# Cross attention with a routed feed-forward: value products of 16 heads in one visit, and two operations padded to all rows or columns of the array

**Profiler page.** One profiled execution on the slowest core, in us unless ns is written; L12 is line 12 of the kernel. 1 busy time (PEld: TensorE's weight loads), 2 busy tenths in 40 slices (PEclk: granted clock), 3 DMA queues, 4 the chain that ended last, 5 costly groups with the idle time before them and its releaser, 6 DMA issues.

```text
span 1594.5 us, 39584 instructions
## 1 busy us (share of the span) xinstructions
PE 1506.3 (94%) x15438; PEld 1210.1 (76%) x15438; DVE 1188.9 (75%) x2880; ACT 891.7 (56%) x1450; POOL 424.2 (27%) x600
## 2 busy tenths in 40 slices
PE   6899999999999999999999999879999999999998
PEld 5677777777778777878877787757777777777776
DVE  4787788767887788778777877667777777777775
ACT  4567666666667667767776777543342423333332
POOL 3223222222223223222322232112323232222221
PEclk9999999999999999999999999999999999999999
DMA  7466545554566556645654665402221212121221
GB/s 185 120 174 164 156 126 154 150 152 135 141 161 160 153 137 162 170 135 154 162 155 133 157 167 145 117 30 70 66 68 54 80 54 80 54 80 54 70 64 40
DMA packets 150480, 190.89 MB, mean 120 GB/s; under 512 B 17631, under 2 KB 101146, under 8 KB 150298
## 3 DMA queue, kind: packets, MB, share of 16 engines
q1 hardware_dynamic: 150298, 188.38, 43.1%
HBM read 53.01 MB, written 33.55 MB: 54 GB/s over the span
## 4 chain that ended last, share of the span: by engine, by line
PE 89%; DVE 5%; issue 3%; ACT 2%; DMA 1%; SPq 0%; ACTq 0%
PE s_ps L1195 12%; PE st_ps L1213 12%; PE pp_ps L1075 11%; PE pv_ps L1023 9%; PE s_ps L980 8%; PE pp_ps L1048 7%; PE st_ps L1008 7%; PE pp_ps L1083 5%; PE pp_ps L1069 4%; PE pv_ps L1031 3%; PE t_ps L999 3%; DVE negmax L729 2%; PE pp_ps L1161 2%; PE s_ps L1202 2%; ACT pT L636 1%
## 5 line engine op out<-in xcount | busy, mean ns | idle before, releaser
L729 DVE TENSOR_REDUCE negmax<-s_ps 128x8 f32<-128x1024 f32 x256 | 312.4, 1221 | 90.7 <-PE s_ps L980 83.4
L585 ACT ACTIVATE pT<-st_ps 128x1024 f32<-128x1024 f32 x256 | 262.7, 1026 | 101.9 <-PE st_ps L1008 101.8
L1213 PE MATMUL st_ps<-w_hi,q_packed 128*128 128x256 f32 x1024 | 213.2, 294 | 0.7 <-DVE q_packed L840 0.7
L1195 PE MATMUL s_ps<-k_packed,w_hi 128*128 128x512 f32 x512 | 172.8, 419 | 18.4 <-ACT pT L636 18.4
L1023 PE MATMUL pv_ps<-pT,v 128*32 128x128 f32 x4096 | 166.5, 278 | 24.8 <-DVE attn L742 12.5
L456 POOL TENSOR_TENSOR q_parts<-q,q_parts 128x1024 bf16<-128x1024 f32 x32 | 68.3, 2134 | 446.0 <-ACT q_parts L579 446.0
L980 PE MATMUL s_ps<-k_packed,q_packed 96*128 96x128 bf16 x2048 | 158.7, 221 | 18.4 <-issue 13.7
L1213 PEld LDWEIGHTS st_ps<-w_hi,q_packed 128*128 128x128 f32 x1024 | 168.4, 189 | 9.8 <-issue 6.4
L628 ACT ACTIVATE offhotT<-pv_ps 96x512 bf16<-96x512 bf16 x31 | 18.4, 592 | 253.1 <-PE pv_ps L1182 253.1
L1008 PE MATMUL st_ps<-q_packed,k_packed 98*128 98x128 bf16 x2048 | 158.9, 221 | 0.2 <-DMA q_packed<-negmaxT 0.2
L980 PEld LDWEIGHTS s_ps<-k_packed,q_packed 96*128 96x128 bf16 x2048 | 124.1, 98 | 44.3 <-issue 29.0
(11 more groups left out here) (179 smaller groups left out, 3511.7 us busy)
## 6 DMA issues: line engine op xcount, KB each, us to landing
q_packed<-q_parts SPq DMA_DIRECT2D x192, 256.0 KB, 3.8
k_packed<-k_parts SPq DMA_DIRECT2D x192, 256.0 KB, 4.4
xin<-in_x_dram SPq DMA_DIRECT2D x32, 512.0 KB, 3.8
cin<-in_ctx_dram SPq DMA_DIRECT2D x32, 512.0 KB, 3.9
x_scratch<-xb SPq DMA_DIRECT2D x32, 512.0 KB, 4.3
xin<-x_scratch SPq DMA_DIRECT2D x32, 512.0 KB, 4.6
out_dram<-xb SPq DMA_DIRECT2D x32, 512.0 KB, 3.2
q_packed<-negmaxT SPq DMA_DIRECT2D x128, 8.0 KB
```

The costliest lines, as they stand in the source:

```text
L585: a.activation(pT[u % 2][:], st_ps[:], ACT.Exp, scale=DH ** -0.5).then_inc(s_exp, 1)
L729: v.tensor_reduce(own, s_ps[:].rearrange("p (h s) -> p h s", s=P), AX_X, ALU.max, negate=True).then_inc(s_red, 1)
L1195: t.matmul(h_ps[m % 2], w[:, c, e, :].bitcast(F32R), x[n % 2][:, c, :].bitcast(F32R), start=(k == 0 and c == 0), stop=False)
L1213: t.matmul(o, h[n % 2][:, m, tok].bitcast(F32R), w[:, m, :].bitcast(F32R), start=(m == 0 and k == 0), stop=False)
```

**Starting point.**

- median of three runs: 1589.47 us (1589.0 to 1594.07)
- profiled execution: 1596.52 us, its span 1594.5 us
- TensorE matmul busy: 1506.3 us, 94%
- TensorE weight loads busy: 1210.1 us, 76%
- VectorE busy: 1188.9 us, 75%
- ScalarE busy: 891.7 us, 56%
- GpSimd busy: 424.2 us, 27%
- granted TensorE clock: 0.993
- chain that ended last: PE 89%, DVE 5%, issue 3%, ACT 2%, DMA 1%
- value products (L1023): 4096 matmuls, 166.5 us busy, 278 ns each
- DMA of packed keys, issue to landing: 4.4 us

**Computes.**

```python
def xattn(q, k, v):                       # per batch
    wq, wk, wv = q @ wq_w.T + wq_b, k @ wk_w.T + wk_b, v @ wv_w.T + wv_b
    probs = softmax(einsum('bthd,bshd->bhts', wq, wk) / 4)
    return einsum('bhts,bshd->bthd', probs, wv).reshape(b, t, d) @ wo_w.T + wo_b
def ffn(x):
    top1 = argmax(x @ Wg.T)
    xhat = layernorm(x)
    for e in range(8):
        h = gelu((xhat * ln_scale[e] + ln_bias[e]) @ W1[e] + b1[e])
        y += (top1 == e) * (h @ W2[e] + b2[e])
    return y
x = x + xattn(layernorm(x), ctx, ctx)
x = x + ffn(layernorm(x))
```

**Modification.**

`values` is called once per batch, in the odd step, and runs all 16 heads. Its second eight wait for the exponentials of the same step's unit, where before they came a step later. The copy of the transposed values (`keep_pvT`) and its turn (`turn_pv`) move to the next even step; VectorE's `norm` stands ahead of `maxima` in every odd step. The turn of the maxima takes a 128-column tile of which columns 32 to 127 are zeros (set once), and writes 128 partitions of PSUM. The mask product takes 96 rows where it took 8; `far_sel` is zero in the others.

```diff
-        far_sel = sb("far_sel", [E, MC * EC, HID], BF16)
+        far_sel = sb("far_sel", [3 * EP, MC * EC, HID], BF16)
...
-        negmax_p = [sb(f"negmax_p{n}", [P, 2, HC, C], BF16) for n in range(2)]
+        negmax_wide = [sb(f"negmax_wide{n}", [P, P], BF16) for n in range(2)]
...
+        negmax_p = [wide[:, 0:2 * H].rearrange("p (i j m) -> p i j m", i=2, m=C) for wide in negmax_wide]
...
+        maxT_wide = t_ps[:, D:D + P // 2].bitcast(BF16)
...
             def keep_pvT(n, b):
-                act.wait_ge(s_pv, at(UNITS, n, C * (b + 1)))
+                act.wait_ge(s_pv, at(GB, n, b + 1))
...
             def exp(n, u):
-                wait(act, s_pv, at(UNITS, n, u - 1))
+                wait(act, s_pv, at(GB, n, u // C))
...
                     if done and u % 2 == 0:
                         keep_attn(*done)
-                    if done and u % 2 == 1:
-                        keep_pvT(*done)
+                    if u % 2 == 0 and turned_at(n, u + 1):
+                        keep_pvT(*turned_at(n, u + 1))
...
-                    if more2 and u == 5:
+                    if done and u % 2 == 1:
                         norm(*done)
                     if later(n, u, 3):
                         maxima(*later(n, u, 3))
-                    if done and u % 2 == 1 and not (more2 and u == 5):
-                        norm(*done)
...
-                t.transpose(maxT_ps, negmax_p[b % 2][:].rearrange("p i j m -> p (i j m)"), ident_bf[:]).then_inc(s_mt, 1)
+                t.transpose(maxT_wide, negmax_wide[b % 2][:], ident_bf[:]).then_inc(s_mt, 1)
...
-            def values(n, u):
-                b, m = u // C, u % C
-                pe.wait_ge(s_exp, at(UNITS, n, u + 1))
-                if m == 0:
-                    wait(pe, s_nrm, at(GB, n, b))
-                if u == 0:
+            def values(n, b):
+
+                wait(pe, s_nrm, at(GB, n, b))
+                if b == 0:
                     pe.wait_ge(s_pe, at(ITEMS, n, ITEMS))
-
-                for j in range(HC):
-                    h = m * HC + j
+                for h in range(H):
+                    m, j = h // HC, h % HC
+                    if j == 0:
+                        pe.wait_ge(s_exp, at(UNITS, n, C * b + m + 1))
                     strip, block = h % 4 * HP, h // 4 * P
                     mm = t.matmul(pv_ps[strip:strip + HP, block:block + P], v1[n % 2][:, b, h, :],
-                                  pT[u % 2][:, j * P:(j + 1) * P], start=True, stop=True)
+                                  pT[m][:, j * P:(j + 1) * P], start=True, stop=True)
                 mm.then_inc(s_pv, 1)
...
-                t.matmul(h_ps[m % 2], far_sel[:, EC * m:EC * (m + 1), :], offhotT[n % 2][0:E, :],
+                t.matmul(h_ps[m % 2], far_sel[:, EC * m:EC * (m + 1), :], offhotT[n % 2][:],
                          start=False, stop=True).then_inc(f_h, 1)
...
             def even(n, u):
-                ahead, nxt, done, before = later(n, u, 3), later(n, u, 2), turned_at(n, u), later(n, u, -1)
+                ahead, nxt, done, kept = later(n, u, 3), later(n, u, 2), turned_at(n, u), turned_at(n, u + 1)
                 if ahead:
                     scores(*ahead)
                 scoresT(n, u)
                 items(n, u)
-                if u == 4:
-                    values(*before)
                 if done:
                     project_out(*done)
-                if u == 6:
-                    values(*before)
                 if nxt:
                     turn_max(nxt[0], nxt[1] // 2)
-                if u in (0, 2) and before[0] >= 0:
-                    values(*before)
+                if kept:
+                    turn_pv(*kept)
...
                 scoresT(n, u)
-                if done:
-                    turn_pv(*done)
                 items(n, u)
-                values(n, u - 1)
...
                 if done:
                     turn_attn(*done, nxt)
+                values(n, u // C)
                 if n == LAST and u == 7:
-                    values(n, u)
                     turn_logits(0)
```

More of the change, by code:

```diff
@@ L184, in xattn_moe @@
             "ffn_bias_in_psum", "ffn_bias_kept", "bo_in_psum", "ffn_weights_step"))
-        s_rowh = sem("bias_rows_by_head")
+        s_rowh, s_wide = sem("bias_rows_by_head"), sem("max_columns_cleared")
         ld_x, ld_c = [sem(f"x_loaded{n}") for n in range(2)], sem("ctx_loaded")
@@ L440, in _ @@
             g.memset(far_sel[:], 0.0).then_inc(s_pc, 1)
+            for wide in negmax_wide:
+                g.memset(wide[:, 2 * H:P], 0.0).then_inc(s_wide, 1)
             def norm(n):
@@ L632, in gelu @@
                 if n == 0:
-                    act.wait_ge(s_pv, at(UNITS, LAST, UNITS - 1 + m // 2))
+                    act.wait_ge(s_pv, GB * GROUPS)
                 wait(act, f_hl, at(MC, n - 1, m + 1))
@@ L1148, in _ @@
                 scores(0, u)
+            pe.wait_ge(s_wide, 2)
             turn_max(0, 0)
```

**Outcome.** The edit saved 2.5% of the run time.

| | before | after |
|---|---|---|
| median of four runs | 1591.68 us | 1550.66 us |
| profiled execution, its span | 1594.5 us | 1552.6 us |
| feed-forward group, median start to start | 16.27 us | 15.83 us |
| attention group, mean of 24 between 200 and 1000 us | 31.80 us | 30.96 us |

The ratio is 0.9746, 95% interval 0.9717 to 0.9775: 41 us faster by the medians. The forecast was 1560 us with a range of 1538 to 1577. By the two rows at the bottom the halves give 32 x 0.44 = 14 us and 32 x 0.84 = 27 us, together 41.

What follows compares the result with a forecast made beforehand. TensorE was taken to bound both halves; from 1589.5 us, 16 for attention and 13 for the feed-forward masks were subtracted, giving about 1560 us, range 1538 to 1577.

Steps and rivals of the forecast that it cites:

- TensorE bounds both halves: Whole kernel: TensorE is the limit in the attention and feed-forward halves, busy for 94% of the span.
- the masks, forecast 13 us: Feed-forward half: mask products lose some 0.1 us on leaving and alike on entry, five times per group; 13 us in all.
- the stretch that gives nothing: Attention, from turn of maxima to next group's scores: a DMA chain of 8.3 us sets the length; savings become wait.
- the other stretch, forecast 0.5 us per group: Attention group's other 23 us: fewer entries and exits, less work moved in and a costlier turn of maxima; 16 us.
- The count: Attention half: narrow-mode visits fall from nine to four per group, with three entries and exits gone in the other 23 us.
- The price: Attention value visits: each costs 0.25 us of entry and 0.2 of exit beside its work.
- the half visit of work that moves in: Attention group's other 23 us: eight heads of value products are added there, costing 0.37 us.
- The way to the other side: Value products: ScalarE's exponentials 0.5 us late in each of 128 batches, ending at about 1605 us; chance of slower 0.06.

**Why the gain was forecast, and why it came out larger.**

In this part a *unit* is one of the eight steps of TensorE in a group of four batches, and a *visit* is a run of products in a narrow mode of the array (128 by 32 or 8 by 128) among products of the full one.

**The main cause.** The change made the kernel 41 us faster, 1591.68 to 1550.66 us (ratio 0.9746, 0.9717 to 0.9775), for the most part because TensorE enters and leaves other modes of its array less often. Three parts of it were measured:

- The masks, padded from 8 to 96 rows, are no visits any more. Alone in the kernel before they gave 14 us (ratio 0.9911).
- The value products make four visits per group where they made eight. With one visit more per batch and the same products, the odd units took 0.28 to 0.30 us longer in the median and the kernel 16 us (ratio 0.9845), so 0.29 us is the price of a visit beside its work.
- The padded turn of the maxima and the new order of turns and norms hold the other 11 us or so. About 7 are the padding: with both paddings taken back the kernel took 21 us more (ratio 0.988), of which 14 are the masks.

What the order gives is mostly one wait traded for another. TensorE's idle time ahead of the value products fell from 24.8 to 0.7 us in the whole kernel, and already to 2.4 in the kernel with eight value visits per group in the new order. But its idle time ahead of the last product of the output projection rose from 5.0 to 26.4 us, and ahead of the turn of the maxima from 0.3 to 15.1. The 16 us hold only in the new order: with the copy and turn of the transposed values back in the odd unit and the norm behind the maxima, the merged visits and both paddings took 1.4% longer than the kernel before (ratio 1.0143).

The Trainium skill says of this in "TensorEngine Tiling (Array Packing)", section "Tiling Modes", that changing the mode drains TensorE. The traces fit that: eight heads held the array for 0.58 us and sixteen for 1.01, so the second eight cost 0.43 and about 0.15 is paid once per visit, on leaving. On entry 0.09 us is seen where nothing waits (0.32 us from a last projection product to the visit, 0.23 to another such product).

**Right: TensorE bounds both halves.** It was busy for 94% of the span, and the chain of waits had it at 89%.

**Right: the masks, forecast 13 us.** The forecast priced an 8-row product at 0.1 us on leaving and the same on entry, five times per group. The feed-forward group fell from 16.27 to 15.83 us, 14 us in all.

**Right: the stretch that gives nothing.** It was forecast that from the turn of maxima in unit 2 to the next group's scores (unit 5) nothing would be gained, because the DMAs that pack the keys set its length. It took 8.34 us in the mean before and 8.41 after (25 groups each), though about 0.5 us of work left it: three half visits of value products, 2.1 us with their entries, made way for one full visit and one more turn of the transposed values, 1.6 us. The cause was as forecast in most groups: the scores started 0.09 us after the last pack had landed in 16 of 25 groups before and in 23 of 26 after, and with the store of x moved behind that pack the stretch took 7.73 to 7.75 us in 24 of 25 groups (7.89 in one) and the kernel 1528.42 us (ratio 0.9586). In the other groups before, the shortest of which took 7.77 us, the scores started later than that after the landing and TensorE was the limit; there the saving went into a wait that the forecast didn't name, for VectorE's remainder of the turned attention (0.69 us in the group read at 627 us).

**Wrong, with a sum that came near by luck: the other stretch, forecast 0.5 us per group.** From unit 5 over the group's end to unit 2 the gain was 31.80 - 8.34 less 30.96 - 8.41, 0.9 us, that is 29 us where 16 stood. Three terms of the sum were off:

- *The count.* The forecast had nine visits per group fall to four, and three of the five that go in this stretch. By the timeline five stood in it and three are left, so two go here; the other three go in the stretch that gains nothing.
- *The price.* It was put at 0.25 us of entry and 0.2 of exit, from one visit that started 0.50 us after the product ahead. Of that distance only 0.09 us was entry and about 0.18 a wait for VectorE's norm. A visit costs 0.29 us. Two visits are 0.58 us, and the half visit of work that moves in takes 0.43, not 0.37: by the forecast's own terms 0.15 us would have been left.
- *What was left out.* The turn of the transposed values moves as well: of its four per group three stood in this stretch before and two after, and one takes 0.36 to 0.47 us, which makes up for the half visit. And waits ended: those for the norm, 0.48 us in units 5, 7 and 1 together (medians), and two of 0.19 us each around the first products of unit 6 (in 21 of 25 groups), the first of them for the maxima. About 0.5 us came back as a wait for the maxima in unit 6, where a value visit had covered them.

Together 0.58 and 0.48 and 0.38 less 0.5 is 0.9 us.

**The way to the other side** named in the forecast was that ScalarE's exponentials would be late for the value products. They were not: the page puts 0.7 us of TensorE's idle time ahead of the value products in the whole kernel, and ScalarE's exponentials at the end of it. The real danger was another engine: without the move of the turn, the attention's turn waited 22.6 us for VectorE's norm in the whole kernel (0.39 us in one unit read), and the kernel took 1616.27 us.

**Open.** No run has the new order without merged visits and without the padded turn, so the 4 us or so that are left for the order rest on a difference with an uncertainty as large. Whether unit 4 would shorten if VectorE were ready sooner is open too: the one run on it, with VectorE's remainder of the turned attention ahead of the maxima, took 1557.52 us and made VectorE wait 2.39 us for ScalarE instead.

**What to carry to other kernels.**

Count the changes of array mode in TensorE's order, stretch by stretch, and price one by the distance of starts around it, at a place where nothing waits: the place chosen here held a wait for VectorE of 0.18 us beside 0.09 us of entry. The two small products that took zeros to 96 rows or 128 columns here were cheaper padded than alone in their own mode. When work of an in-order engine is moved or merged, ask what it was covering: here eight heads in the even unit had given VectorE time for its norm, and the merge paid only together with the move of the norm's input half a batch ahead. And split the period into stretches by what ends each; work that left a stretch that waits for a DMA gained nothing here, and moving the DMA ahead of a store in its queue gained 25 us.

**What the runs showed of the hardware.**

A product of 96 rows by 128 columns stands among products of the full array without a gap (0.23 us to the next); one of 8 rows takes 0.32, and 0.09 on entry. The other surprise is the clock. After some of the waits of about 1 us TensorE's next step ran at the lower level: the windows of the kernel after (busy times of the engines, granted clock, DMA share, GB/s) around a wait of 1.18 us that ends at 720.19, ahead of the scores of unit 5:

```profile
716.00:720.00 4.00, 2.33 (x22) 1.84 (x19) 3.48 (x8) 2.57 (x6) 2.02 (x3) 1.00 0.53 169
720.00:724.00 4.00, 3.81 (x34) 3.67 (x38) 1.94 (x4) 1.79 (x3) 0.76 (x2) 0.57 0.40 131
```

0.57 of full speed is mostly the level of 1.2 GHz. The eight scores products took 1.01 us instead of 0.62, and unit 5 took 4.64 us where it took 3.10 at 2.4 GHz. In three of 24 groups of the kernel after this happened, each time behind a unit 4 of 4.64 us or more, but behind one of 4.76 it did not. In the kernel before it happened in three groups too, with waits of 1.43 to 1.99 us ahead, so it is no part of the 41 us. With the store moved behind the last pack it happened in none of 24. So a wait for a DMA can cost TensorE as much again in the step behind it (1.54 us after 1.18 here). That is part of why moving the store gained 25 us where at most 16 were expected: of the 0.69 us by which its mean group is shorter (30.96 to 30.27), unit 5 gives 0.2.
